# A four-layer block for one sequence per core: another order for the maxima, the queries and the values in the first attention

## The edit

In attention 0 the second half of the queries (`qs` 1) moves from before the first maxima phase to behind it, and the first stream's values move from between `mx` 2 and `mx` 3 to ahead of `mx` 0. The maxima of groups 0 and 1 are turned singly, each as soon as it is split, and no longer as a pair after `mx` 3 (groups 2 and 3 stay a pair); ScalarE copies group 0 and VectorE group 1, where ScalarE copied both. The exponential phase `ex(0, 0)` now comes ahead of `mx` 3 and `ex(0, 1)` right behind it, and the second stream's values come behind `ex(0, 1)`. One dummy matmul ahead of `mx` 0 goes. The later attentions are unchanged.

```diff
@@ def attention_phases(a):
-    stack = {0: [("q", a), ("ctx",), ("k", a), ("qs", a, 0), ("ks", a, 0), ("qs", a, 1)],
+    stack = {0: [("q", a), ("ctx",), ("k", a), ("qs", a, 0), ("ks", a, 0)],
@@
     if a == 0:
-        scores = maxima(0) + split(0) + maxima(1) + split(1) + maxima(2) + split(2) + values[0] + maxima(3) + split(3) + values[1] + mt(1)
-        scores += ex(0, 0, 1) + copied + mt(3) + ex(1, 0, 1) + pv(0, 0, 1)
+        scores = values[0] + maxima(0) + split(0) + [("qs", a, 1)] + maxima(1) + split(1) + mt(0) + maxima(2) + split(2) + ex(0, 0) + mt(1)
+        scores += maxima(3) + split(3) + ex(0, 1) + values[1] + copied + mt(3) + ex(1, 0, 1) + pv(0, 0, 1)
         scores += [("o_t", a, 0)] + pv(1, 0, 1) + [("ot", a, 0)]
@@ def on_scalar(a, g):
-    return g < (2, 3, 1)[a]
+    return g < (1, 3, 1)[a]
@@ def turned_with(a, g):
-    return (g - 1, g) if a == 0 else (g,)
+    return (g - 1, g) if (a, g) == (0, 3) else (g,)
@@ KEEP_UP = {
-    ('z_t', 0): (24, 0), ('q', 0): (4, 0), ('mx', 0, 0): (0, 1), ('mt', 0, 3): (1, 0),
+    ('z_t', 0): (24, 0), ('q', 0): (4, 0), ('mt', 0, 3): (1, 0),
```

## The program it belongs to

```python
def _mha(x, ctx, mask, qw, qb, kw, kb, vw, vb):       # H = 16 heads of 16 features
    q = _split_heads(x @ qw + qb)
    k = _split_heads(ctx @ kw + kb)
    v = _split_heads(ctx @ vw + vb)
    scores = jnp.einsum('bqhd,bkhd->bhqk', q, k) / np.sqrt(D // H).astype(np.float32)
    if mask is not None:
        scores = scores + mask
    probs = jax.nn.softmax(scores, axis=-1)
    out = jnp.einsum('bhqk,bkhd->bqhd', probs, v)
    return out.reshape(x.shape[0], x.shape[1], D)

ca = _mha(layernorm(x), ctx, mask, ...)               # attention 0
...                                                   # self attention 1, FFN, fp8 FFN, masked attention 2, experts
```

## Baseline

| what | value |
|---|---|
| median of 3 runs | 135.17 us (134.68 to 137.37) |
| profiled execution, its own time | 134.59 us |
| span of its slowest core | 132.8 us (all cores 132.0 to 132.8) |
| PE (TensorE) busy | 123.2 us, 93% of the span |
| DVE (VectorE) busy | 82.4 us, 62% |
| ACT (ScalarE) busy | 60.7 us, 46% |
| POOL (GpSimd) busy | 50.6 us, 38% |
| chain that ended last | PE 54%, DVE 22%, POOL 11%, ACT 4%, issue 4%, DMA 3% |

### Its profile

How to read it: one execution, slowest core, us unless ns; L and a number is a source line. 1 busy time by engine, 2 the same in 40 slices (tenths; PEclk the granted TensorE clock), 3 DMA queues, 4 the chain that set the end, 5 groups by cost and what they waited for, 6 DMA issues and landing times.

```text
span 132.8 us, 2620 instructions; the slowest of 8 cores (132.0 to 132.8 us)
## 1 busy us (share of the span) xinstructions
PE 123.2 (93%) x979; PEld 101.6 (76%) x979; DVE 82.4 (62%) x251; ACT 60.7 (46%) x136; POOL 50.6 (38%) x93
## 2 busy tenths in 40 slices
PE   6987999989999999998999998899999998999990
PEld 6877997468897876657899997799776667887680
DVE  2426384356356997373666999753384485679882
ACT  4324518759367179665237706465604651140100
POOL 8600438005999551000570002625012799640000
PEclk9999999999999999999999999999999999999999
DMA  3989999830000008900000000000000000000002
GB/s 101 171 226 355 332 360 291 296 127 0 0 0 0 7 0 299 332 9 0 0 0 5 0 0 0 0 5 0 2 0 0 5 0 0 0 0 0 5 0 79
DMA packets 3920, 9.98 MB, mean 75 GB/s; under 512 B 1247, under 2 KB 2244, under 8 KB 3268
## 3 DMA queue, kind: packets, MB, share of 16 engines
q1 hardware_dynamic: 3764, 9.80, 23.1%
q10 hardware_dynamic: 144, 0.02, 0.1%
HBM read 9.55 MB, written 0.26 MB: 74 GB/s over the span
## 4 chain that ended last, share of the span: by engine, by line
PE 54%; DVE 22%; POOL 11%; ACT 4%; issue 4%; DMA 3%; DVEq 0%; POOLq 0%
POOL w_lo L575 8%; PE ring L1187 7%; PE ring L1177 5%; PE ring L1294 5%; PE ring L1289 4%; PE obank L1198 4%; PE ring L1321 3%; DVE Z L862 3%; DMA X<-in_x 3%; PE obank L1187 3%; PE ring L1363 2%; PE ring L1223 2%; PE obank L1418 2%; PE ring L1355 2%; PE ring L1324 2%
## 5 line engine op out<-in xcount | busy, mean ns | idle before, releaser
L1177 PE MATMUL ring<-busy 128*128 128x256 f32 x137 | 24.0, 322 | 1.8 <-POOL busy L511 1.1
L1177 PEld LDWEIGHTS ring<-busy 128*128 128x128 f32 x137 | 20.2, 214 | 2.7 <-POOL busy L511 1.1
L721 ACT ACTIVATE probs<-ring 77x512 f32<-77x512 f32 (+1 forms) x32 | 17.1, 605 | 6.0 <-PE ring L1363 5.8
L948 DVE TENSOR_REDUCE mxv<-ring 128x2 f32<-128x512 f32 x16 | 9.8, 685 | 2.1 <-PE ring L1324 2.1
L538 POOL TENSOR_TENSOR rstd<-mv,half_neg 128x1 f32<-128x1 f32 x6 | 3.3, 554 | 19.0 <-DVE mv L839 19.0
L667 ACT ACTIVATE q_hi<-ring,col 128x256 fp32r<-128x256 f32 (+1 forms) x12 | 5.1, 424 | 11.7 <-PE ring L1187 11.4
L575 POOL TENSOR_TENSOR w_lo<-w,w_hi 128x512 fp32r<-128x512 f32 x8 | 10.1, 1298 | 0.0
L921 DVE SCALAR_TENSOR_TENSOR q_lo<-ring,col,q_hi 128x256 fp32r<-128x256 f32 (+1 forms) x12 | 4.9, 419 | 7.9 <-ACT q_hi L667 7.7
L540 POOL TENSOR_TENSOR rstd<-mv,half_neg 128x2 f32<-128x2 f32 x4 | 2.8, 701 | 17.3 <-DVE mv L846 17.3
L1289 PE MATMUL ring<-q_hi,sel 128*128 128x256 f32 (+1 forms) x48 | 9.4, 292 | 0.0
L556 POOL CAST mpad<-mxv 128x8 fp32r<-128x8 f32 x12 | 2.4, 202 | 17.8 <-DVE mxv L946 12.5
(11 more groups left out here) (215 smaller groups left out, 292.6 us busy)
## 6 DMA issues: line engine op xcount, KB each, us to landing
w<-in_weights SPq DMA_DIRECT2D x4, 1024.0 KB, 12.4
w<-in_weights SPq DMA_DIRECT2D x6, 256.0 KB, 9.2
w<-in_weights SPq DMA_DIRECT2D x2, 768.0 KB, 12.1
row<-in_rows SPq DMA_DIRECT2D x1, 1408.0 KB, 10.8
X<-in_x SPq DMA_DIRECT2D x1, 256.0 KB, 3.6
w_raw<-in_w_t SPq DMA_DIRECT2D x1, 256.0 KB
out<-X SPq DMA_DIRECT2D x2, 128.0 KB, 1.7
ctx_raw<-in_ctx SPq DMA_DIRECT2D x1, 77.0 KB
```

What stands on the lines that cost most here:

```text
L721: a_.activation(probs[s][0:np_, 2 * (gb % 2) + row_half(s, ph[3]), :], b[0:np_, :], ACT.Exp, scale=QSCALE).then_inc(c.counted("act_read", ...
L948: ins = v.tensor_reduce(mxv[:, gr, :, p, ph[2] // 2 % 2], b[:, :].rearrange("p (t k) -> p t k", t=TT), AX.X, ALU.max)
L1177: mm(b[:, 0:2 * P], busy[:, 0:P], busy[:, :], start=True, stop=True)
```

## Expected

TensorE was to set the pace until the first maxima are turned, with the split of the last maxima deciding the second turn. That turn stayed at 21.7, the sum was zero, giving 135.0 us, range 134.1 to 135.9.

## On the chip

Slower: a run takes 3.0% more time than it did.

The changed kernel takes 138.96 us (median of 5 runs, 138.55 to 139.19), where the kernel before takes 135.17 us (median of 5 runs beside it). The ratio is 1.0297, with a 95% interval of 1.0272 to 1.0322: slower by 3%. It compares the three fast runs of each kernel (the other two of each count as slow), so it is not the quotient of the two medians.

A forecast was written before the change was run, and what follows sets the result against it.

The forecast's parts named there:

- the sum: Over the first attention's changes: gains lost in the wait for the last maxima, total zero, give or take 0.5 us.
- the second turn comes at 21.7 against 21.70: First attention: the split of mx 3 ends near 21.7, when TensorE comes to the second turn; before, it came at 21.70.
- ScalarE's copies of the second queries: Behind qs 1: two copies begin 0.58 after its start, take 1.27, until 18.14; mx 2 cannot begin before 18.2.
- VectorE's reduction and copy of group 1: VectorE has mx 2 from 18.8 to 19.6, then the copy, about 0.4; mx 3 is reduced from about 20.25 to 21.05.
- The handovers that the prediction did count: Four new ones claimed, three named: queries to mx 2, copy of group 1 ahead of mx 3, split to second turn.
- The prediction's own sentence for the other side: If each new handover costs 0.2 us more, the second turn slips to 22.5 and the kernel takes about 135.8 us.
- the earlier start of the exponentials: First attention: some 1.5 us earlier, claimed lost in the wait, since block 1 waits for its maxima.

## Review

### Why the prediction was wrong

The prediction was 135.0 us, no change, with a range of 134.1 to 135.9; measured are 138.96 us, 3% slower.

**The main cause, which the sum did not have: on some core of each run TensorE falls to half clock.** In the profiled execution core 0 is granted half clock from about 16.0 to 26.2 us and takes 136.9 us, where the median core takes 134.05 us. Since the slowest of eight cores is the time, it is enough that it happens to one of them, and it did in every one of the five runs. This is the step that failed first: the prediction took each duration from rows at full clock and, without giving a reason, put at nothing what the new order does to the clock.

That the new order is not needed for such a fall, and that a wait of TensorE can cause one, is shown in the old order: with one wait of 0.49 us put ahead of the first maxima the kernel took 140.17 us, with one or two cores at a mean clock of 0.951 or lower in every run; with four dummy matmuls working through the same wait it took 135.0 us, and no core fell. In the new order dummies at all its waits, 18 more of them, kept every core at full clock in four runs, but the kernel still took 138.27 us.

**The removed dummy is not to blame by itself.** Taken out of the old order, it changed nothing (134.68 against 134.75 us). Put back singly or doubly into the new one, it left falls to half clock of some 10 us in seven of eight runs.

**What in the new order lets the clock fall stays open.** Core 0 of the changed kernel fell behind the wait of 0.26 us ahead of the first maxima. With two dummies there, core 6 fell at 20.7 us, although TensorE had stood still for no more than 0.09 us between 15.0 and 20.6 us; in the kernel before it stands still as long there and keeps the clock. So waits that the profile shows are not the whole of it, and the 18 dummies do not part the two, as they fill waits and add work. Nor does the length of a single idle tell which one does harm: one of 0.77 us that ends near 10.4 us, where TensorE waits for the context, stands in both kernels, and TensorE kept the clock behind it. With the same program and the same idle of 0.25 to 0.26 us one core of eight fell in the profiled execution. The Trainium skill (TensorE: Matmul & The Clock Gate, Part 1) says that the window in which the chip watches TensorE's activity is free-running and does not reset when a kernel starts; that cores with the same program differ fits this, and no run here tests it.

**The step "the second turn comes at 21.7 against 21.70" was mis-sized by 0.7 us, and the path to it was another.** The second turn is that of the maxima of groups 2 and 3, on which the last exponentials wait. On a core at full clock it came 7.23 us behind the end of the keys, before it was 6.51. The prediction let ScalarE's copies of the second queries set the third maxima phase, and VectorE's reduction and copy of group 1 the fourth. It did not add up TensorE's own list, which now has two single turns and the first exponential phase's scores between the maxima phases. On that core TensorE worked almost without a pause: the third phase began at 18.54 us, right behind the turn of group 0 (18.51), where the copies had ended at 18.40; the fourth's matmuls ended at 20.73, where VectorE had been done with its copy at 20.61. The handovers that the prediction did count were nearly as late, for they were too short in its sum. When its times are moved by 0.13 us, so that the keys end where they did on that core, the copies of the second queries began 0.4 us later than put, TensorE's third maxima phase 0.5 us, the reduction of the fourth 0.6 us. The prediction's own sentence for the other side had handovers at 0.2 us more each (it counted four and named three) and the second turn near 22.5; that turn is what a core at full clock did.

**One term was missing behind it.** A turn that TensorE reaches from a wait takes 0.68 us, the same turn in an unbroken stream 0.41 us; in the new order with dummies right ahead of it, it took 0.41 us again. With that the new order costs 1.0 us in the first attention. The one run with a dummy put back in which no core had a long fall took 136.30 us, 1.55 us above the kernel before on its chip. Of those, 1.0 us is the stage, and 0.3 to 0.4 us a later start of VectorE in the third attention, which every trace of the new order shows and no run explains; the rest is within the spread of the cores' starts.

**Right was** that the earlier start of the exponentials would be lost in the wait for the last maxima. On a core at full clock the first exponential comes 4.6 us behind the end of the keys, where it came 5.8 us behind; those of the second block, which wait for the pair turned last, come 8.9 us behind, where they came 7.9 us behind.

In the profiled executions the slowest core takes 4.1 us more than before (136.9 against 132.8 us). The median core takes 1.7 us more (134.05 against 132.35 us), of which 1.0 us is the first attention. The rest is the distance of the slowest core from the median one, 2.85 us with core 0 at half clock and 0.45 us before; the larger part is the clock. By the time of the kernel it is 2.7 us (138.96 against the 136.30 us of the one run without a long fall).

### What to carry to other kernels

Before a reordering that changes what TensorE does and where it waits, ask what the slowest of all cores does, not the median one, and look at each core's granted clock: a wait of half a microsecond cost 0.3 us by itself and over 5 us by the clock. If one wait can't be avoided, filling just that wait with dummy work can be enough, as it was in the old order; in the new order filling the first wait alone was not, and dummies spread over the whole stage landed on the path and cost as much as they saved. And where one engine stood as the pace-maker without a gap, as VectorE did here, a new order that puts other work between its pieces should be summed for every engine, TensorE's own list included, with measured handovers, and with the longer time of a group that TensorE starts from a wait.

### What the runs showed of the hardware

The granted clock fell to half within 1 us behind an idle of 0.26 us on core 0 of the changed kernel, and 2.5 us behind the one of 0.49 us in the old order with a wait. With two dummies ahead of the first maxima of the new order it fell on core 6 although TensorE was busy for 5.51 of the 5.60 us from 15.0 to 20.6 us. On core 0 of the changed kernel it came back some 10 us later, with TensorE busy all the while. It fell on single cores (8 of 40 in the changed kernel), in one run on one core and in another on three. In the 26 runs of the kernel before that stood beside the experiments, on two chips, no core had a mean clock below 0.985 and one of 208 a short fall (0.987), though its trace too has an idle of 0.77 us that ends near 10.4 us on core 1. Behind that one TensorE hardly stands still there until the exponentials (0.08 us near 20.4 and 0.12 us near 22.5 us on core 6); one more idle of half a microsecond near 16 us was enough to bring a core down in every run.
